# An adapter-routed FFN: two PSUM banks for the output scale, two for the product with p

## What was changed

Banks of PSUM.

psOs gets a second bank and psPre goes from three banks to two. The output scale of tile s now waits for the eviction of tile s-2 instead of s-1, and the product of tile s for the freeing of tile s-2 instead of s-3. The order between the eviction of m and the next product into psM, which the old wait implied, gets a wait of its own ahead of the new m at t = 1. Two views of the setup move to other banks.

```diff
-    NPRE = 3
+    NPRE = 2
+    NOS = 2
...
-        psOs = ps("ps_oscale", [P, QW], F32)
+        psOs = ps("ps_oscale", [P, NOS, QW], F32)
...
-        psMax = psPre[:, 1, 0:P]
-        psR0 = psOs[:, 0:QW // 2].bitcast(BF16).rearrange("p (t n) -> p t n", t=T)
+        psMax = psOs[:, 1, 0:P]
+        psR0 = psOs[:, 0, 0:QW // 2].bitcast(BF16).rearrange("p (t n) -> p t n", t=T)
...
-                    nc.scalar.activation(scaled[:, s % OSB, :], psOs[:], ACT.Copy).then_inc(oscale_ok, 1)
+                    nc.scalar.activation(scaled[:, s % OSB, :], psOs[:, k.at(UN, s) % NOS], ACT.Copy).then_inc(oscale_ok, 1)
...
-                        pe.wait_ge(oscale_ok, k.at(UN, s + 1))
-                        mm(psOs[:], rT[:, k.par, t, :], oparts[:, sl], start=True, stop=True).then_inc(os_done, 1)
+                        if k.at(UN, s) >= NOS:
+
+                            pe.wait_ge(oscale_ok, k.at(UN, s))
+                        mm(psOs[:, k.at(UN, s) % NOS], rT[:, k.par, t, :], oparts[:, sl], start=True, stop=True).then_inc(os_done, 1)
...
                             with pe.If(new == 1):
+                                if t == 1:
+
+                                    pe.wait_ge(oscale_ok, k.at(UN, s + 1))
                                 product_m(q, M_CHUNKS[t], 1 - k.par)
```

More of the change, by code:

```diff
@@ L149, in adaln_ffn @@
         psR = psT[:, 0, 0:QW // 2].bitcast(BF16).rearrange("p (t n) -> p t n", t=T)
-        psMax = psPre[:, 1, 0:P]
-        psR0 = psOs[:, 0:QW // 2].bitcast(BF16).rearrange("p (t n) -> p t n", t=T)
+        psMax = psOs[:, 1, 0:P]
+        psR0 = psOs[:, 0, 0:QW // 2].bitcast(BF16).rearrange("p (t n) -> p t n", t=T)
         psW = [psPre[:, 0].bitcast(F16).rearrange("p (c n) -> p c n", c=HALF),
-               psOs[:].bitcast(F16).rearrange("p (c n) -> p c n", c=HALF)]
+               psOs[:, 0].bitcast(F16).rearrange("p (c n) -> p c n", c=HALF)]
         ids_in = sem("ids_in")
```

## The program it belongs to

```python
def lora(x, A, B, ids):                       # x: 8 entries of 512 x 2048
    Bx = jnp.einsum('bni,bri->bnr', x, B[ids])
    return jnp.einsum('bnr,bor->bno', Bx, A[ids])          # rank 16, scaling 1

def ffn(x, weight, bias, gate_w, in_channel_scale, out_channel_scale):
    routing = jax.nn.softmax(x @ gate_w.T, axis=1)         # 8 experts
    in_scale = routing @ in_channel_scale
    out_scale = routing @ out_channel_scale
    return x * in_scale @ jnp.sign(weight).T * out_scale + bias

out = x + ffn(lora(x, A, B, ids), ...)
```

## Where the time went without the edit

| | before |
|---|---|
| median of 3 runs | 411.36 us |
| the profiled execution | 411.48 us, span 409.7 us |
| TensorE busy | 375.7 us (92%) |
| VectorE busy | 215.1 us (53%) |
| ScalarE busy | 210.6 us (51%) |
| GpSimd busy | 244.4 us (60%) |
| chain that ended last | PE 71%, DMA 9%, POOL 7%, ACT 6% |

### One profiled run, no edit

The page is one execution under the profiler, slowest core; times in us unless marked ns, Lnnn a source line. Parts: engine busy times, 40 slices in busy tenths (PEclk is TensorE's granted clock), DMA queues, the critical chain, the costliest instruction groups (busy, mean ns, idle before and its releaser), DMA issues.

```text
span 409.7 us, 6138 instructions
## 1 busy us (share of the span) xinstructions
PE 375.7 (92%) x1982; PEld 198.7 (49%) x1982; DVE 215.1 (53%) x412; ACT 210.6 (51%) x354; POOL 244.4 (60%) x237
## 2 busy tenths in 40 slices
PE   0759989999999999999999999999999999998894
PEld 0645645655554545454545454555554555554331
DVE  5652332256953345365943245465933245366995
ACT  1567976465844334465834344456734344465552
POOL 3351205999789433199899241399899151499022
PEclk9979999999999999999999999999999999999998
DMA  7999995907765353267566253276566445262366
GB/s 238 416 410 411 411 421 158 354 2 258 256 207 207 102 206 107 99 239 276 206 207 218 102 193 142 100 252 225 209 206 208 161 146 187 103 226 103 136 241 239
DMA packets 40957, 87.98 MB, mean 215 GB/s; under 512 B 4698, under 2 KB 5850, under 8 KB 38618
## 3 DMA queue, kind: packets, MB, share of 16 engines
q1 hardware_dynamic: 40922, 87.53, 58.5%
HBM read 53.67 MB, written 33.55 MB: 213 GB/s over the span
## 4 chain that ended last, share of the span: by engine, by line
PE 71%; DMA 9%; POOL 7%; ACT 6%; issue 3%; SPq 1%; DVE 1%; ACTq 1%; POOLq 0%; DVEq 0%
PE ps_m L849 22%; PE ps_pre L998 20%; PE ps_x_T L826 11%; DMA x_rows<-in_L_ffn_weight_dram 9%; PE ps_p_T L835 7%; POOL x_rows L436 6%; PE ps_oscale L996 6%; PE ps_pre L849 2%; ACT scaled L535 2%; ACT scaled L592 2%; PE ps_p_T L843 1%; ACT m_rows L512 1%; PE ps_p_T L858 1%; ACT x_T L509 1%; SPq L311 0%
## 5 line engine op out<-in xcount | busy, mean ns | idle before, releaser
L436 POOL TENSOR_TENSOR x_rows<-x_rows,bias_rows 128x512 f32<-128x512 f32 x128 | 158.0, 1273 | 14.0 <-DMA bias_rows<-in_L_ffn_bias_dram 14.0
L803 DVE TENSOR_TENSOR ps_pre<-ps_pre,scaled 128x512 f32<-128x512 f32 x124 | 86.3, 696 | 141.8 <-ACT scaled L592 113.2
L509 ACT ACTIVATE x_T<-ps_x_T 128x512 f32<-128x512 f32 x128 | 73.9, 597 | 112.4 <-PE ps_x_T L826 98.9
L998 PE MATMUL ps_pre<-m_rows,p_T 128*128 128x512 f32 x256 | 131.3, 593 | 0.3 <-DVE x_rows L794 0.3
L849 PE MATMUL ps_m<-sign_w_T,g_parts 128*128 128x512 fp8e4 x448 | 104.6, 381 | 0.0
L592 ACT ACTIVATE scaled<-ps_oscale 128x512 f32<-128x512 f32 x128 | 76.3, 596 | 25.3 <-PE ps_oscale L996 25.1
L826 PEld LDWEIGHTS ps_x_T<-ident,x_rows 128*128 128x128 f32 x512 | 61.3, 142 | 55.6 <-issue 47.6
L794 DVE TENSOR_TENSOR x_rows<-ps_pre,x_rows 128x512 f32<-128x512 f32 x124 | 85.6, 690 | 3.3
L462 POOL TENSOR_TENSOR g_parts<-g_full,g_parts 128x512 f16<-128x512 f32 x24 | 27.9, 1161 | 88.3 <-ACT g_parts L503 88.3
L826 PE MATMUL ps_x_T<-ident,x_rows 128*128 128x128 f32 x512 | 76.0, 277 | 0.0
L849 PEld LDWEIGHTS ps_m<-sign_w_T,g_parts 128*128 128x128 f16 x448 | 43.7, 98 | 55.6 <-issue 13.3
(11 more groups left out here) (109 smaller groups left out, 166.1 us busy)
## 6 DMA issues: line engine op xcount, KB each, us to landing
x_rows<-in_x_dram SPq DMA_DIRECT2D x32, 1024.0 KB, 5.1
out_dram<-x_rows SPq DMA_DIRECT2D x31, 1024.0 KB, 4.3
x_rows<-in_L_ffn_weight_dram SPq DMA_DIRECT2D x16, 1024.0 KB, 11.0
a_cols<-in_L_cond_A_dram SPq DMA_DIRECT2D x1, 1024.0 KB, 6.1
m_rows<-in_L_cond_B_dram SPq DMA_DIRECT2D x1, 1024.0 KB, 9.0
bias_rows<-in_L_ffn_bias_dram SPq DMA_DIRECT2D x1, 1024.0 KB, 10.5
out_dram<-x_rows SPq DMA_DIRECT2D x4, 256.0 KB, 3.2
out_scale_stack<-p_T SPq DMA_DIRECT2D x9, 32.0 KB
```

Of the source, the lines that this page charges most:

```text
L436: nc.gpsimd.tensor_tensor(xs, xs, biasb[:, q * QW:(q + 1) * QW], ALU.add).then_inc(xbias_ok, 1)
L509: nc.scalar.activation(xT[:, u % XTB], psT[:, u % 2, :].rearrange("p (t n) -> p t n", t=T), ACT.Copy).then_inc(xT_ok, 1)
L803: V.tensor_tensor(to, pre, by, ALU.mult).then_inc(mul_done, 1)
L998: mm(psPre[:, bank(k, s)], pT[:, k.par, t, :], m[:, sl], start=True, stop=True).then_inc(pre_done, 1)
```

## On the chip

The edit cost 0.71% of the run time.

The changed kernel takes 414.43 us (median of 4 runs, 413.62 to 414.54) against 411.34 us (411.30 to 411.40) for four runs of the kernel before: a ratio of 1.0071, 95% interval 1.0053 to 1.0088. It is slower by 3.1 us.

What follows compares the result with a forecast made beforehand. It took TensorE to set the pace in the main part and VectorE to bound the last entry; 2.0 - 1.9 + 2.4 = +2.5 us gave 413.9 us, with 411.8 to 416.5 us expected and slower at 0.80.

Steps and rivals of the forecast that it cites:

- The three terms: Entries without a new m +2.0 us, entries with a new m -1.9 us, the last entry +2.4 us.
- Entries that prepare no new m: Four entries: product of tile 14 waits for the add of tile 12, net loss 0.5 us each, +2.0 us.
- the size of the slip: Tile 14's product, and the transposes of p and r behind it, slip by about 1.05 us.
- The fourth such entry: Entry ahead of the last, counted like the other three without a new m: a net loss of 0.5 us.
- Entries that prepare a new m: Three entries: the rest of the scale bank's waits, 4.6 - 4 x 0.67 = 1.9 us, should be gained: -1.9 us.
- 4.6 us, the sum of all these waits: TensorE's waits for the single output scale bank, 11 places in the main part: all the second bank can give.
- The last entry: Bound by VectorE, which stalls about 0.6 us at each fourth tile: 4 x 0.6 = +2.4 us, all on the end.
- The other side: Slipped products are caught up in each entry's waits, the end costs little: about 408 us; faster had chance 0.11.

## Review

### Why the prediction was right in direction and near in size

**The main cause.** The change took the product's third PSUM bank, which let TensorE run ahead of VectorE wherever VectorE was behind; giving it back, from the idle bank of m, in the five of the eight batch entries that prepare no new m (the matrix that changes with the adapter) turned 414.43 us into 406.56 us (7.1 us less by the traced spans; the kernel before took 411.43 us in the same series). The second scale bank did help: with it taken away from the changed kernel the time rose to 418.29 us. That gain was smaller than the loss.

**The sum.** The prediction was +2.5 us, 413.9 us, and slower; measured is +3.1 us by the medians. In the traces the eight entries give +2.5 us and the setup -0.36 us, but the traced run is the shortest of its four. What makes the other three 0.8 us longer stays open. The three terms were each off, in both directions, and part of the agreement is that these errors cancelled.

**Entries that prepare no new m: predicted +2.0 us, measured +3.05 us.** The mechanism was as told: the softmax puts VectorE behind, the product of tile 14 must wait for the add of tile 12, and the transposes, the eviction of r_T and the next entry's first scale follow. (TensorE already stands still one tile earlier, 0.58 us at tile 13 for the add of tile 11.) The step that failed is the size of the slip, put at 1.05 us from the add's end alone. Counted from the start of the entry, the scale of tile 15 came 1.22 us later than before: the product starts 0.06 us behind the end of the add, and having waited it takes 1.13 us instead of 1.02. The second scale bank takes 0.53 us of this back at the boundary between the entries, where the first scale no longer waits, and +0.69 us is left in each of three entries (32.09 us before, 32.78 us after). The 0.26 us that this bank gains at tile 11 is lost again, since tile 14 waits for the same add either way.

The fourth such entry, the one ahead of the last, was taken to be like the others and lost 0.98 us. It has no transposes for a later entry between its last tiles: before, its scales of tiles 11 to 14 came 1.08 us apart, against 1.5 us in the other three, and it took 31.80 us. With two banks its products wait 2.2 us for VectorE's adds at tiles 11 to 14, and it takes 32.78 us, as the others do.

With only the scale bank taken back the first three entries took 33.3 us, with only the product bank given back 31.3 us. So the third product bank is worth 1.2 to 1.5 us in such an entry (33.3 - 32.09 and 32.78 - 31.3) and the second scale bank 0.5 to 0.8 us; each is worth more where the other one is there too.

**Entries that prepare a new m: predicted -1.9 us, measured -2.7 us.** The prediction took 1.9 us of idle time, which the profile put down to the scale bank, as the whole price, and as lying in these entries. Two steps failed here. In the trace only six of the waits lie there, 0.24 us each and 1.4 us in all; one of 0.53 us lies in the entry ahead of the last. And a wait costs more than its idle time. Two PE rows of the kernel before, at such a wait:

```profile
130.69 0.60 PE L826 MATMUL ps_x_T<-ident,x_rows 128*128 128x128 f32 x4
131.53 0.39 PE L996 MATMUL ps_oscale<-out_scale_stack,r_T 72*128 72x512 bf16 x1 [0.24 <-ACT scaled L592]
```

and the same two of the changed kernel:

```profile
131.02 0.60 PE L827 MATMUL ps_x_T<-ident,x_rows 128*128 128x128 f32 x4
131.46 0.38 PE L999 MATMUL ps_oscale<-out_scale_stack,r_T 72*128 72x512 bf16 x1
```

From start to start it was 0.84 us and is 0.44 us: a wait shown as 0.24 us cost 0.40. Two such places in each of three entries make 2.4 of the 2.7 us. Nor was 4.6 us, the sum of all these waits, the most that the second scale bank could give: with the third product bank in the five entries, the kernel was 4.9 us faster than the one before (406.56 against 411.43 us). With the second scale bank taken away from the changed kernel these entries were back at 58.76 us (58.77 us before, 57.87 us after).

**The last entry: predicted +2.4 us, measured +2.14 us.** The step said that VectorE, which leaves the add of each third tile of a block to GpSimd, stalls for 0.6 us at each fourth, four times, and that all of it reaches the end. The stalls are there (4 in number, 2.5 us of waits, the last multiply 2.81 us late). What failed is that all of it reaches the end: the last multiply came 5.5 us before the end and now comes 4.8 us before it, so one stall of 0.7 us was free. With a third bank in the last entry alone the kernel took 412.27 us instead of 414.43 us, and VectorE had no such stall.

The Trainium skill (Perfetto Trace Analysis, Optimization Strategy) says that the same gap repeating on the engine that should be saturated can mean that there are too few buffers for the next tile. The traces agree: four equal gaps of 0.62 us on VectorE came when the product was left with two banks, and with a third bank they were gone.

**The other side.** The way to about 408 us, in which the slip is caught up in waits within each entry, did not come about: what is left of each slip, 0.69 us after the boundary wait has gone, is handed on to the next entry. Nothing there takes it up: the entries with a new m, which follow, take 57.87 us each with a slip ahead of them and 57.86 us where the third bank, given back in the entries before, had removed it.

### What to carry to other kernels

Count a bank by the engine that frees it: ask in which stretches that engine is behind, and whether the engine that fills the bank runs ahead by more tiles than will be left. Totals of waits can look the same before and after (4.6 and 4.7 us, in 11 places each, from 110 to 395 us) while it is their places that decide; cut the trace into stages first. And a bank that a stage leaves idle can serve another tile in that stage: here it was worth 7.9 us to the changed kernel (414.43 to 406.56), and the result lies below both ways of splitting the banks (411.3 and 414.4 us).

The Trainium skill (Perfetto Trace Analysis, Matmul Optimizations) asks that all eight PSUM banks be leveraged. Before and after the change all eight are allocated, at 411.3 and 414.4 us; the same eight, with the bank of m in use in the entries that have no m to compute, gave 406.56 us. So the runs agree if a bank is counted by the stages in which it works.

### What the runs showed of the hardware that was not expected

A wait of TensorE can cost more than the idle time beside it. At the scale of tile 5 of the second entry the profile shows 0.24 us, but the distance from the start of the transposes ahead of it is 0.40 us longer than without the wait. The other 0.16 us is lost overlap: without the wait the scale starts at 131.46, ahead of the end of the transposes' row (131.02 + 0.60 = 131.62, an end that the profile models). The weight load stood still as well; with the wait it starts with its matmul (first line, before the change), without it 0.11 us ahead (second line, after):

```profile
131.53 0.10 PEld L996 LDWEIGHTS ps_oscale<-out_scale_stack,r_T 72*128 72x128 bf16 x1 [0.47 <-ACT scaled L592]
...
131.35 0.10 PEld L999 LDWEIGHTS ps_oscale<-out_scale_stack,r_T 72*128 72x128 bf16 x1
```

That this late load is the reason is likely, but no run shows it alone. The pair of fp32 matmuls of a product that had waited took 1.13 us instead of 1.02 us.

The setup varies by as much without a change of its own. The first output scale started at 80.96 us before and 80.60 us after; in three more kernels with the setup of the changed one it started at 80.99, 80.67 and 80.95 us. The windows of the setup before (stretch; length, then busy us and count of PE, PEld, DVE, ACT and POOL; granted clock; DMA share; GB/s) show a granted clock of 0.75 and 0.91 of full speed:

```profile
20.00:30.00 10.00, 4.45 (x33) 3.92 (x34) 5.15 (x8) 6.66 (x8) 5.51 (x10) 0.75 1.03 408
30.00:40.00 10.00, 9.53 (x63) 5.16 (x62) 2.89 (x6) 7.02 (x8) 1.38 (x2) 0.91 1.02 409
```

and those after 0.83 and 1.00:

```profile
20.00:30.00 10.00, 5.15 (x38) 4.15 (x39) 6.13 (x10) 6.59 (x8) 5.55 (x10) 0.83 1.03 411
30.00:40.00 10.00, 7.76 (x59) 4.53 (x58) 2.18 (x5) 6.78 (x7) 1.32 (x1) 1.00 1.02 410
```

TensorE is busy for about half of the first stretch, in which the DMA engines are busy throughout with the weight. The granted clock is 1.2 or 2.4 GHz, so these means are 6.8 us at the lower level before and 3.4 us after. That alone does not order the setups: with a third product bank in the last entry alone the two stretches had 0.66 and 1.00, again 6.8 us, and the first scale started at 80.67 us.

Nor does the clock settle the 0.8 us of the other three runs of the changed kernel. Its mean was 0.990 to 0.992 in them and 0.995 in the traced run; but with the third bank in the last entry alone a run at 0.989 had a span of 409.9 us and one at 0.990 a span of 410.4 us. The three runs have no trace, and the question stays open.
